# Orders, banks and engine choices of a macaron block laid out anew; four GpSimd waits for VectorE normalisations

**Profile.** How to read it: one execution, slowest core, us unless ns; L and a number is a source line. 1 busy time by engine, 2 the same in 40 slices (tenths; PEclk the granted TensorE clock), 3 DMA queues, 4 the chain that set the end, 5 groups by cost and what they waited for, 6 DMA issues and landing times.

```text
span 88.6 us, 2653 instructions; the slowest of 8 cores (87.7 to 88.6 us)
## 1 busy us (share of the span) xinstructions
PE 78.2 (88%) x1053; PEld 56.5 (64%) x1053; DVE 71.0 (80%) x257; ACT 61.4 (69%) x120; POOL 39.1 (44%) x102
## 2 busy tenths in 40 slices
PE   4997869999998676989999999999999999999820
PEld 1336657898794433555585557566769899889510
DVE  4478797999999996996990869769778999879960
ACT  6385489668575979988989999896651864257410
POOL 4630218003333068899699676999800311000030
PEclk9999999999999999999999999999999999999996
DMA  1889200000000000000000000000000000000042
GB/s 52 157 212 279 99 4 7 0 0 0 0 11 0 0 0 0 4 0 7 0 7 0 0 0 7 0 0 11 0 0 7 0 0 0 0 7 0 0 138 98
DMA packets 1964, 2.46 MB, mean 28 GB/s; under 512 B 224, under 2 KB 1600, under 8 KB 1952
## 3 DMA queue, kind: packets, MB, share of 16 engines
q1 hardware_dynamic: 1952, 2.29, 9.5%
HBM read 1.77 MB, written 0.52 MB: 26 GB/s over the span
## 4 chain that ended last, share of the span: by engine, by line
PE 37%; DVE 28%; POOL 13%; ACT 8%; DMA 6%; SPq 3%; issue 2%
PE ps L533 18%; PE ps L299 16%; DMA x_sb<-inputs 6%; POOL G L522 6%; DVE hl L249 5%; POOL G_last L522 5%; ACT G L499 4%; DVE ql L441 2%; ACT G_last L499 2%; POOL ff_rs L119 2%; DVE ff_zg L238 2%; DVE ff_zs_sb L239 2%; DVE ff_zs_sb L242 2%; DVE ff_bn L84 2%; PE ps L322 1%
## 5 line engine op out<-in xcount | busy, mean ns | idle before, releaser
L499 ACT ACTIVATE G<-ps 128x1024 f32<-128x1024 f32 x16 | 16.0, 1036 | 1.6 <-PE ps L533 1.6
L119 POOL TENSOR_TENSOR ff_rs<-ff_ve,neg_half 128x2 f32<-128x2 f32 x8 | 6.1, 761 | 16.5 <-DVE ff_ve L92 16.4
L290 POOL TENSOR_TENSOR x_sb<-x_sb,y_sb 128x256 f32<-128x256 f32 x5 | 3.6, 725 | 21.1 <-ACT y_sb L278 21.1
L522 POOL TENSOR_SCALAR_AFFINE_SELECT G<-G 128x256 f32<-128x256 f32 x32 | 11.9, 406 | 2.1 <-ACT G L499 2.1
L522 POOL TENSOR_SCALAR_AFFINE_SELECT G_last<-G_last 128x256 f32<-128x256 f32 x32 | 11.9, 407 | 0.8 <-ACT G_last L499 0.8
L275 ACT ACTIVATE hh<-ps 128x512 f16<-128x512 f32 x16 | 9.3, 599 | 2.3 <-PE ps L299 2.0
L249 DVE SCALAR_TENSOR_TENSOR hl<-ps,hh 128x512 f16<-128x512 f32 x16 | 10.6, 683 | 0.2
L533 PE MATMUL ps<-G,vf 128*32 128x256 f32 x128 | 10.1, 385 | 0.5 <-POOL G L522 0.3
L299 PE MATMUL ps<-w2h,hh 128*128 128x155 f16 x64 | 10.1, 231 | 0.0
L299 PE MATMUL ps<-w2l,hh 128*128 128x155 f16 x64 | 10.1, 232 | 0.0
L499 ACT ACTIVATE G_last<-ps 128x1024 f32<-128x1024 f32 x8 | 7.8, 1036 | 1.0 <-PE ps L533 0.9
(11 more groups left out here) (135 smaller groups left out, 217.2 us busy)
## 6 DMA issues: line engine op xcount, KB each, us to landing
x_sb<-inputs SPq DMA_DIRECT2D x4, 128.0 KB, 4.4
out_x<-x_sb SPq DMA_DIRECT2D x4, 128.0 KB, 2.2
aw_in<-inputs SPq DMA_DIRECT2D x1, 384.0 KB, 5.6
second_in<-inputs SPq DMA_DIRECT2D x1, 320.0 KB, 5.8
stack_in<-inputs SPq DMA_DIRECT2D x1, 192.0 KB, 4.2
first_in<-inputs SPq DMA_DIRECT2D x1, 144.0 KB, 3.3
first_in<-inputs SPq DMA_DIRECT2D x1, 128.0 KB, 3.9
stack_in<-inputs SPq DMA_DIRECT2D x1, 48.0 KB, 5.2
```

The costliest lines, as they stand in the source:

```text
L119: e.tensor_tensor(self.rs[:, s, :], self.ve[:, s, :], self.m.neg_half[:, :], ALU.pow).then_inc(self.rstd, 1)
L290: e.tensor_tensor(xs, xs, self.y_sb[:, s, :], ALU.add).then_inc(self.done_pool, 1)
L499: e.activation(self.squared(b, part, pair), self.score_pair(b, part, pair), ACT.Square, bias=1.0, scale=0.25 / (WS * WS)).then_inc(self.sq ...
L522: last = e.affine_select(out=g[:, k:k + 2, :], in_=g[:, k:k + 2, :], compare_op=ALU.is_ge, fill=0.0, base=0, pattern=[[0, 2], [1, P]], cha ...
```

**Old kernel.**

| what | value |
|---|---|
| median of three runs | 90.09 us (89.71 to 90.66) |
| the profiled execution's own time | 90.35 us |
| its span, slowest core | 88.6 us (cores 87.7 to 88.6) |
| granted TensorE clock, mean of each core | 0.984 to 0.999 |
| TensorE busy | 78.2 us (88%) |
| VectorE busy | 71.0 us (80%) |
| ScalarE busy | 61.4 us (69%) |
| GpSimd busy | 39.1 us (44%) |
| chain that ended last | PE 37%, DVE 28%, POOL 13%, ACT 8%, DMA 6% |

**Task.**

```python
def mole(x, W, b, A, Bm, Rw):                 # 3 experts of rank 8, gates by softmax
    gates = softmax(x @ Rw)
    zg = (x @ A[e]) * gates[e]
    return x @ W + b + (1 / 8) * sum(zg[e] @ Bm[e])

def feed_forward(x):                          # 128 -> 512 -> 128
    return mole(relu(mole(x, W1, b1, A1, B1, R1)), W2, b2, A2, B2, R2)

def attention(x):                             # 16 heads, features of q and k: 16, of v: 8
    # phi(x) = [1, x/2, (x (x) x)/(4*sqrt(2))]; phi(q).phi(k) = ((1 + q.k/4)**2 + 1) / 2
    A = tril(phi(q) @ phi(k).T)
    return ((A @ v) / rowsum(A)) @ Wo

x = x + 0.5 * feed_forward(layernorm(x))      # x: (32, 256, 128)
x = x + attention(layernorm(x))
x = x + 0.5 * feed_forward(layernorm(x))
```

**Patch.** The helpers and the arithmetic stay; the five lists, the bank tables and some engine choices are others.

- Banks: nearly every entry of the three tables is another one.
- GpSimd: four waits for VectorE normalisations are added (`xn`); masks come in another order; it no longer does the residuals of sequences 2 and 3 after feed-forward 1, nor that of sequence 2 at the end.
- Those three residuals go to VectorE, straight out of PSUM, and their three copies on ScalarE (`y_out`) are gone.
- Normalisation: feed-forward 1 sequence 2 and feed-forward 2 sequence 2 go from ScalarE to VectorE, feed-forward 2 sequence 3 and attention sequence 1 from VectorE to ScalarE.
- Attention on ScalarE: `q_hi(2,0)` and `q_hi(3,0)`, the values of sequence 0 (`v_full`) and the sums of (2,0) and (2,1) come; `v_full(3)` and the sums of (3,0) go to VectorE.
- TensorE: the projection `k` of sequence 1 moves ahead of the first scores; `zsT(2,0)` and `adapters2(0)` of the last feed-forward move ahead of `zsT(1,3)`; small warm-up matmuls are 19 in place of 21, in other places.

```diff
         ff2 = FeedForward(nc, ctx, "ff2", m, [[(1, 0), (1, 1)], [(2, 0), (1, 2)], [(2, 1), (1, 3)], [(2, 2)], [(2, 3)]], {
-            "xT": [1, 3, 3, 3], "hidden": [[3, 0], [1, 4], [5, 0], [3, 4]],
-            "y": [2, 1, 7, 0], "gates": {0: 0}, "zsT1": [4, 0, 4, 6], "zsT2": [3, 3, 4, 1]})
+            "xT": [2, 0, 7, 1], "hidden": [[7, 2], [6, 1], [6, 7], [3, 2]],
+            "y": [3, 0, 4, 7], "gates": {0: 6}, "zsT1": [1, 3, 1, 1], "zsT2": [2, 1, 1, 1]})
...
@@ gpsimd @@
+            value_ones()
             pool.wait_ge(ff1.variance, 1)
             f1.rstd(0)
             pool.wait_ge(ff1.variance, 2)
             f1.rstd(1)
+            pool.wait_ge(ff1.xn, 1)
+            value_pads()
             pool.wait_ge(ff1.variance, 3)
             f1.rstd(2)
-            pool.wait_ge(zeros, 2)
-            value_pads()
...
-            pool.wait_ge(ff1.y_read, 3)
-            f1.residual(2)
-            pool.wait_ge(ff1.y_read, 4)
-            f1.residual(3)
             pool.wait_ge(att.variance, 3)
             a.rstd(2)
             pool.wait_ge(att.squares, 2)
+            a.mask(0, 2, 1)
             a.mask(0, 2, 0)
-            pool.wait_ge(att.squares, 4)
+            pool.wait_ge(att.squares, 5)
             a.mask(0, 1, 0)
-            a.mask(0, 2, 1)
-            pool.wait_ge(att.squares, 5)
+            pool.wait_ge(att.squares, 6)
+            a.mask(0, 1, 1)
             a.mask(0, 0, 1)
-            pool.wait_ge(att.squares, 6)
             a.mask(0, 0, 0)
...
-            pool.wait_ge(att.squares, 8)
+            pool.wait_ge(att.squares, 7)
             a.mask(1, 2, 1)
+            pool.wait_ge(att.squares, 9)
+            pool.wait_ge(att.xn, 2)
+            a.mask(1, 1, 1)
...
+            pool.wait_ge(att.squares, 16)
+            pool.wait_ge(ff2.xn, 1)
+            a.mask(2, 0, 1)
...
+            pool.wait_ge(ff2.xn, 2)
+            a.mask(3, 2, 0)
...
@@ vector, first scores @@
             dve.wait_ge(att.k_hi_act, 1)
             a.k_rest(0)
-            dve.wait_ge(att.rstd, 2)
-            a.norm(1)
+            dve.wait_ge(att.xT_hi, 2)
+            a.xT_lo(1)
             dve.wait_ge(att.q_hi_act, 2)
             a.q_rest(0, 1)
-            dve.wait_ge(att.v_hi, 1)
-            a.v_full(0)
+            dve.wait_ge(ff1.y_ps, 3)
+            f1.residual(2)
+            dve.wait_ge(ff1.done, 1)
+            a.stats(2)
+            dve.wait_ge(att.v_full_act, 1)
             a.v_lo(0)
...
@@ vector, the end @@
             f2.logits(2)
+            dve.wait_ge(ff2.y_ps, 1)
+            f2.residual(0)
             dve.wait_ge(ff2.exps, 3)
             f2.gates(2)
...
-            f2.residual(0)
+            dve.wait_ge(ff2.y_ps, 3)
+            f2.residual(2)
...
@@ tensor, first scores @@
             a.k_lo(0)
+            warm_up(3, 7)
             pe.wait_ge(ff1.zs, 4)
             f1.zsT(2, 2)
+            pe.wait_ge(att.xn_act, 2)
+            a.xT(1)
+            a.v(0)
             f1.zsT(2, 3)
-            a.v(0)
+            pe.wait_ge(att.k_rest, 1)
+            pe.wait_ge(att.xT_hi, 2)
+            a.k_hi(1)
+            pe.wait_ge(att.xT_lo, 2)
+            a.k_lo(1)
...
@@ tensor, last feed-forward @@
+            f2.z1_lo(3)
+            f2.zsT(1, 2)
+            pe.wait_ge(ff2.zsT_dve, 1)
+            f2.adapters2(0)
+            f2.hidden_hi(3, 1)
...
             pe.wait_ge(ff2.zs, 3)
             f2.zsT(1, 3)
...
-            f2.zsT(2, 0)
+            pe.wait_ge(ff2.zsT_act, 4)
             f2.adapters2(1)
             pe.wait_ge(ff2.zs, 4)
             f2.zsT(2, 2)
-            pe.wait_ge(ff2.zsT_act, 4)
-            f2.adapters2(0)
```

More of the change, by code:

```diff
@@ L844, in _ @@
             f2.rstd(0)
+            pool.wait_ge(att.squares, 15)
+            a.mask(2, 0, 0)
+            pool.wait_ge(att.squares, 16)
+            pool.wait_ge(ff2.xn, 1)
+            a.mask(2, 0, 1)
             pool.wait_ge(att.squares, 18)
             a.mask(2, 1, 1)
-            pool.wait_ge(att.squares, 19)
-            a.mask(3, 2, 1)
             a.mask(2, 1, 0)
             pool.wait_ge(att.squares, 20)
-            a.mask(3, 2, 0)
+            a.mask(3, 1, 1)
+            a.mask(3, 1, 0)
             pool.wait_ge(ff2.variance, 2)
             f2.rstd(1)
+            pool.wait_ge(att.squares, 21)
+            a.mask(3, 2, 1)
             pool.wait_ge(att.squares, 22)
-            a.mask(3, 1, 0)
-            a.mask(3, 1, 1)
+            pool.wait_ge(ff2.xn, 2)
+            a.mask(3, 2, 0)
             pool.wait_ge(att.squares, 23)
@@ L931, in _ @@
             f1.h_lo(0, 1)
+            dve.wait_ge(ff1.rstd, 4)
+            f1.shift(3)
+            dve.wait_ge(ff1.h_hi, 3)
+            f1.h_lo(1, 1)
             dve.wait_ge(ff1.xT_hi, 3)
             f1.xT_lo(2)
-            dve.wait_ge(ff1.h_hi, 3)
+            dve.wait_ge(ff1.h_hi, 4)
             f1.h_lo(1, 0)
@@ L978, in _ @@
             a.k_rest(0)
-            dve.wait_ge(att.rstd, 2)
-            a.norm(1)
+            dve.wait_ge(att.xT_hi, 2)
+            a.xT_lo(1)
             dve.wait_ge(att.q_hi_act, 2)
             a.q_rest(0, 1)
-            dve.wait_ge(att.v_hi, 1)
-            a.v_full(0)
+            dve.wait_ge(ff1.y_ps, 3)
[3 more added lines that the diff above has]
+            dve.wait_ge(att.v_full_act, 1)
             a.v_lo(0)
[L986 to L989, removed]
             dve.wait_ge(att.stats, 3)
             a.mean_var(2)
+            dve.wait_ge(ff1.y_ps, 4)
+            f1.residual(3)
+            dve.wait_ge(att.k_hi_act, 2)
+            a.k_rest(1)
             dve.wait_ge(att.rstd, 3)
             a.norm(2)
+            dve.wait_ge(ff1.done, 2)
+            a.stats(3)
             dve.wait_ge(att.q_ps, 2)
             a.q_hi(1, 0)
+            dve.wait_ge(att.xT_hi, 3)
+            a.xT_lo(2)
             dve.wait_ge(att.q_hi_dve, 1)
@@ L1042, in _ @@
             f2.stats(0)
-            dve.wait_ge(att.v_full_act, 1)
-            a.v_lo(2)
             dve.wait_ge(ff2.stats, 1)
             f2.mean_var(0)
+            dve.wait_ge(att.v_full_act, 2)
+            a.v_lo(2)
+            dve.wait_ge(att.sums_ps, 8)
+            a.sums(1, 0)
+            a.q_rest(3, 1)
+            dve.wait_ge(ff2.rstd, 1)
+            f2.norm(0)
             dve.wait_ge(att.ytok_ps, 2)
             a.normalise(1)
[L1049 to L1052, removed]
             dve.wait_ge(att.yT_hi, 2)
@@ L1074, in _ @@
             f2.logits(0)
+            dve.wait_ge(ff2.exps, 1)
+            f2.gates(0)
             dve.wait_ge(att.yT_hi, 3)
             a.yT_lo(2)
-            dve.wait_ge(ff2.exps, 1)
-            f2.gates(0)
+            dve.wait_ge(att.sums_ps, 16)
+            a.sums(3, 0)
             dve.wait_ge(att.out_ps, 3)
@@ L1082, in _ @@
             f2.stats(2)
+            dve.wait_ge(ff2.stats, 3)
+            f2.mean_var(2)
             dve.wait_ge(att.ytok_ps, 4)
             a.normalise(3)
[L1085 to L1088, removed]
+            dve.wait_ge(ff2.rstd, 3)
+            f2.norm(2)
             dve.wait_ge(ff2.h_hi, 1)
-            f2.h_lo(1, 0)
+            f2.h_lo(0, 0)
             dve.wait_ge(att.yT_hi, 4)
             a.yT_lo(3)
[L1093 to L1096, removed]
+            f2.h_lo(0, 1)
             dve.wait_ge(att.out_ps, 4)
             a.residual(3)
+            dve.wait_ge(ff2.xT_hi, 3)
+            f2.xT_lo(2)
             dve.wait_ge(att.done, 4)
@@ L1230, in _ @@
             a.q_hi(0, 0)
+            act.wait_ge(att.shift, 2)
+            a.norm(1)
             act.wait_ge(att.k_ps, 1)
             a.k_hi(0)
-            act.wait_ge(ff1.zsT_ps, 7)
+            act.wait_ge(att.xT_ps, 2)
+            a.xT_hi(1)
+            act.wait_ge(att.q_rest, 1)
+            a.q_hi(0, 1)
             f1.zsT(2, 2)
@@ L1236, in _ @@
             f1.zsT(2, 3)
-            act.wait_ge(att.q_rest, 1)
-            a.q_hi(0, 1)
-            act.wait_ge(ff1.y_ps, 4)
-            f1.y_out(2)
             a.v_hi(0)
-            f1.y_out(3)
-            act.wait_ge(att.xT_ps, 2)
-            a.xT_hi(1)
+            a.v_full(0)
+            act.wait_ge(att.k_ps, 2)
+            a.k_hi(1)
             act.wait_ge(att.s_ps, 1)
+            a.square(0, 2, 0)
             a.square(0, 2, 1)
-            a.square(0, 2, 0)
             act.wait_ge(att.s_ps, 2)
-            a.square(0, 1, 1)
-            a.square(0, 1, 0)
+            a.square(0, 0, 0)
             act.wait_ge(att.xT_ps, 3)
             a.xT_hi(2)
+            a.square(0, 0, 1)
             act.wait_ge(att.s_ps, 3)
-            a.square(0, 0, 1)
-            act.wait_ge(att.k_ps, 2)
-            a.k_hi(1)
-            a.square(0, 0, 0)
+            a.square(0, 1, 0)
+            a.square(0, 1, 1)
             act.wait_ge(att.v_ps, 2)
             a.v_hi(1)
-            act.wait_ge(att.k_ps, 3)
             a.k_hi(2)
+            act.wait_ge(att.q_ps, 3)
+            a.q_hi(2, 0)
             act.wait_ge(att.s_ps, 4)
+            a.square(1, 2, 1)
             a.square(1, 2, 0)
```

(240 more changed lines are left out.)

392 lines of the change are left out of this document (161 added, 231 removed).

**Effect.** Run time went down by 1.1%.

| | before | after |
|---|---|---|
| median of ten runs each | 90.29 us | 89.17 us |
| ratio after to before | | 0.9888, 95% interval 0.987 to 0.9906 |
| the profiled execution's own time | 90.35 us | 89.15 us |
| its span, slowest core | 88.6 us | 87.4 us |
| TensorE / VectorE busy | 78.2 / 71.0 us | 76.9 / 70.0 us |

What follows compares the result with a forecast made beforehand. The prediction took VectorE to bound the kernel until the first scores and TensorE late. Its terms, -1.40 + 0.63 = -0.8 us, gave 89.3 us, and two warm-ups less 89.1 us, range 87.7 to 91.1.

Steps and rivals of the forecast that it cites:

- the main term: Ahead of the first scores: sequence 1's k projection, 1.66 us, fills 1.40 us of TensorE's idle time, counted as -1.40 us.
- the 1.31 us that TensorE is idle behind the first scores: Stretch behind the first scores: no gain counted, since squares and masks still follow on each other.
- The gate transpose and the second adapters: Sequence 0's, moved ahead of the transpose opening the last chain: cost 0.33 and 0.30 us on TensorE, which has no gap there.
- The tail itself: Last chain of the kernel: it keeps its length, as one residual takes another's place.
- Two warm-up matmuls less: TensorE's warm-ups: two fewer take the forecast from 89.3 to 89.1 us.
- the 89.3 us of the sum: Whole kernel: forecast time from -1.40 + 0.63 = -0.8 us, before counting the two warm-ups less.
- VectorE's list up to the first scores: Before the first scores: length hardly changes, so the low part of q ending at 31.43 us stays within some tenths.
- GpSimd's new waits: GpSimd: they cost little, with masks at 406 ns each and 1.63 us free in the stretch of the first masks.
- ScalarE gets more copies between the squares: Slower case at the first squares: late masks stall TensorE, giving about 91.2 us; any slower result had chance 0.30.
- 0.63 us paid: Ahead of the last chain: full TensorE cost of moving sequence 0's gate transpose and second adapters there.
- the two wrong terms: -1.40 us for the k projection ahead of the first scores, +0.63 us for gate transpose and adapters; sum -0.8 us.

**Why the prediction was right, and for which reasons it was not.**

The forecast was 89.1 us, 1.0 us below the 90.09 us that it started from, and the kernel took 89.17, 1.1 us (1.1%) below the 90.29 us measured beside it. The direction and the size were right, the size by luck: the main term named the right move, the k projection of sequence 1 taken ahead of the first scores, but gave it the wrong size and the wrong mechanism, and the masks, the larger measured part, were put at nothing.

**Main cause, shown.** ScalarE and GpSimd fed TensorE's score and sum products too late in the attention. Two things of the new layout mended that:

1. *Masks in the order in which their squares are ready.* Before, GpSimd stood idle for 0.34 and 0.83 us while a squared pair waited. With only three entries of GpSimd's list moved in the kernel before, two TensorE pauses of 0.24 and 0.25 us vanished and the kernel ran 0.3% faster (ratio 0.9968, interval 0.9949 to 0.9986); counted from the first attention scores, the last rounds of the last feed-forward came 0.46 us earlier. Before, 6.6 us of the chain of waits between the first scores and 47.17 us were GpSimd's masks; after the change, none there.
2. *A copy off ScalarE's list between the squares.* The earlier k projection let ScalarE copy that k at 31.46 us, ahead of the first square, where before it stood between the last two squares of sequence 0 (0.48 us from start to start). The next sequence's last-key scores then started 7.03 us after the first scores in place of 7.40. One copy of the same size put back there in the kernel after cost 0.52 us at those scores and 0.53 us at the last rounds (0.6% in time). In the kernel before with the masks moved, nearly all of that copy cut gave 0.18 of the 0.37 us. What gives the other 0.19 is not shown; in that trace the projection's matmuls on TensorE and its low part on VectorE, which the change moved too, both end just in time for the scores. Those two came second: with four of the six matmuls and most of the low part cut, singly or together, while the copy stood, the scores moved by nothing.

From the first scores to the last rounds the change saves 0.92 us in the traces. The moved masks alone gave 0.46 of them, and with the copy cut on top 0.61; the remaining 0.31 us, 0.19 of them at the scores of sequence 1, were not tried singly. The slowest core's first scores came 0.11 us earlier, which is within the scatter of the cores (30.77 to 31.54 us before, 31.13 to 31.36 after).

**Point by point.**

- *The k projection, 1.66 us, fills 1.40 us of TensorE's idle time ahead of the first scores, and moves the end by that.* This step failed, in size and in mechanism. TensorE's idle time up to 31.5 us fell only from 1.40 to 1.04 us. The size: 0.276 us is the length of one matmul, but they overlap. Timeline of TensorE at that projection after the change:

```profile
30.24 0.28 PE L533 MATMUL ps<-axh,awh 128*128 128x256 f16 x1 [0.28 <-DVE kl L445]
30.36 0.27 PE L533 MATMUL ps<-axh,awl 128*128 128x256 f16 x1
30.47 0.27 PE L533 MATMUL ps<-axh,awh 128*128 128x256 f16 x1
30.57 0.27 PE L533 MATMUL ps<-axh,awl 128*128 128x256 f16 x1
```

  They start 0.11 us apart (30.24 to 30.57 for three steps), so six are about 0.65 us. The page "TensorE: Matmul & The Clock Gate" of the Trainium skill, section "Back-to-back issue gap", gives N / 2.4 + 2.5 ns at the full clock as the gap of an isolated matmul, 109 ns by that formula for 256 columns; the trace, a row of such matmuls each with its own weight load, agrees with its 0.11 us. The mechanism: with four of those matmuls left out at their old place, time and start of the next scores stayed as with the masks moved alone (ratios 0.9954 and 0.9968, intervals overlapping), and six more there cost 0.27 us for 0.65. TensorE was not what bound there first. What bound was the list of squares on ScalarE, and the copy that went with the projection brought about half of the 0.37 us.

- *Nothing is to be had from the 1.31 us that TensorE is idle behind the first scores, since squares and masks follow on each other.* Failed: a term put at nothing is where most of the gain came from. They do follow on each other, but the order of masks and one copy among the squares were free to change, which is worth 0.46 us and up to 0.37 us. TensorE's idle time from 31.5 to 40 us did not shrink (1.31 us before, 1.63 after): the work behind it came earlier instead.

- *The gate transpose and the second adapters moved ahead of the last chain cost 0.33 + 0.30 us.* Too large, by the same misreading: their four matmuls take 0.27 us from the start of each pair to that of the next operation (0.15 us for the transpose and 0.12 for the adapters). The tail itself kept its length, as forecast: 6.62 us before and 6.63 after, from the gate transpose that opens it to the last one.

- *Two warm-up matmuls less are worth the 0.2 us between the 89.3 us of the sum and the forecast.* No run shows this term. All that the change does ahead of the first scores came to 0.11 us at the slowest core, within the scatter of the cores.

- *VectorE's list up to the first scores stays within some tenths.* Right: they start at 31.36 us in place of 31.47.

- *GpSimd's new waits cost little.* Right: without them the ratio is 0.9893, with them 0.9888.

- *ScalarE gets more copies between the squares and the masks come late by as much*, the way to a slower kernel, put at 91.2 us (outside the forecast's own range of 87.7 to 91.1, and 0.63 us paid leave 0.5 us for a piece of idle time that no row shows by itself). ScalarE is indeed what binds there, and a copy there costs its whole 0.52 us. The change took one out at the critical place and put its added ones ahead of the first square or behind the scores of sequence 1, so the sign came out the other way.

So the two wrong terms, -1.40 and +0.63, gave -0.8 us by errors that cancelled, which is luck; what the runs showed in their place were two feeding lists, GpSimd's with -0.46 us and ScalarE's with -0.18 of the -0.37 us at the scores of sequence 1, the rest of which stays open.

**A reading that misled.** The profile of the kernel before names VectorE's low part of k as what ended the wait ahead of the last-key scores of sequence 1, 0.37 us at their weight load:

```profile
38.84 0.15 PEld L533 LDWEIGHTS ps<-qh,kh 32*128 32x128 f16 x8 [0.37 <-DVE kl L445]
```

With about 0.5 us cut from that low part the scores did not move. It had ended at 38.55 us. Their other condition, the last square, ended at 38.73 us, 0.15 us ahead of the 38.88 us at which they start, and with a copy put back ahead of that square they again start 0.14 us behind its end (38.86 and 39.00 us). Engines that arrive within 0.2 us of each other are told apart by trial, not by the name in the view.

**What to carry to other kernels.**

Where matmuls overlap, a term of TensorE's time is the distance from start to start and not the mean length in a group's row; here the difference was a factor of 2.5. An engine with spare time (GpSimd, 44% busy) can still sit on the chain through the order of its list: look for idle time that ends with the arrival of one input while another piece of ready work stands behind it. When an operation moves, price its copies on the other engines too; here the 0.48 us copy of the moved projection held the scores, and taking four of its six matmuls out changed nothing while that copy stood.

**What the runs showed of the hardware.**

The normalisation (128x128 f32 on VectorE, two instructions) took 0.59 to 0.60 us at the two places where GpSimd waited for it, 0.68 us there without the waits, and up to 0.96 us before the change, where masks ran on GpSimd all through it. The masks' pieces of 128x256 took 0.41 us, also beside the 0.96 us; without the waits single ones took 0.42 and 0.45 us. The page "SBUF — State Buffer" of the Trainium skill, section "Who interferes with whom", says that a VectorE instruction in a two-port mode and a GpSimd operation contend, and that whichever issues first keeps the shared ports for its whole instruction; tensor_scalar, which this normalisation is, is among the operations that can enter such a mode. The traces agree that the two lengthen when they overlap, VectorE by 0.36 us at most over two instructions (0.96 against 0.60) and GpSimd by 0.04 us; that this normalisation runs in such a mode is not shown here. To keep the two apart by waits brought nothing measurable in this kernel (0.9888 with them, 0.9893 without).
